# Weight sums and the last total on VectorE, with loads in another order and alternating buffers

## What was changed

Three things change. The inner weight sums and the second total of the last pass are added on VectorE, and GpSimd adds none; at the first border six of the fourteen half operands are read from the tiles of the sums instead of from DRAM. SyncE issues in another order: the x blocks of the next round ahead of the stores of the round before, the adapter block a_br a round ahead, the weight blocks and their sums one by one. The operand of A22 and the two totals alternate between buffers, and the second total is written to r_sb.

```diff
+    AT_BORDER = [(SS1, 0), (SS1, 1), (S2, 0), (S2, 1), (S3, 1), (A22, 1)]
...
+        xs2 = [xs[A22], at("xs2", 124, [P, 2, QT, P], F32R)]
+        def x_slot(u, f):
+            return xs2[u % 2] if f == A22 else xs[f]
...
+        tb_late = [at(f"tb_late{i}", 49 + 4 * i, [P, HALF, SW], F32) for i in range(2)]
+        def block_at(i, c, n):
+            return tb_late[n] if (i, c) == (0, 1) and n < B22 else tb[n]
...
             def load_total(u, m):
                 q = u % QB
-                if u > BOTH:
-                    sp.wait_ge(s_out[m], 32 * (u - BOTH))
-                else:
+                if u == BOTH:
                     for n in range(4):
-                        sp.wait_ge(s_wist[n], 16 * 2 * NF)
+                        sp.wait_ge(s_wist[n], 16 * stored(n, NF, 0))
+                elif m == 0:
+                    sp.wait_ge(s_fin[1], u - BOTH)
+                else:
+                    sp.wait_ge(s_out[0], 32 * (u - BOTH))
...
             for u in range(NU):
                 i, q = divmod(u, QB)
                 turn = q == QB - 1 and i < LAST
+                if u + 1 < NU:
+                    sp.wait_ge(s_xlo, NF * (u + 1))
+                    load_x(u + 1)
                 if 1 <= u <= BOTH:
                     store_sums(u - 1, 1)
                 if u > BOTH:
-                    for m in range(2):
-                        store_total(u - 1, m)
-                if u + 1 < NU:
-                    sp.wait_ge(s_xlo, NF * (u + 1))
-                    load_x(u + 1)
-                if u + 1 < LOWS:
-                    load_a(u + 1)
+                    store_total(u - 1, 0)
+                    load_total(u, 0)
+                    store_total(u - 1, 1)
+                    load_total(u, 1)
...
+                    if i < LAST and q in (2, 4) and k in (2, 3):
+                        store_sum(i + 1, q // 2 - 1, k - 2)
+                    if i < LAST and q in (3, 5) and k in (1, 2):
+                        store_sum(i + 1, q // 2 - 1, k + 1)
+                    if i < LAST and q in (1, 3) and k >= 3:
+                        c, n = q // 2, k - 3
+                        sp.wait_ge(s_prod, NF * u + k)
...
+                        load_block(i + 1, c, n)
                 if u < BOTH:
                     store_sums(u, 0)
+                if u + 2 < LOWS:
+                    load_a(u + 2)
...
-            sum_blocks(0, 0)                      # GpSimd
-            sum_blocks(0, 1)
-            for u in range(NU):
-                i, q = divmod(u, QB)
-                if i < LAST and q in (2, 4):
-                    sum_blocks(i + 1, q // 2 - 1)
-                if u >= BOTH:
-                    add_last(u)
...
+            def sum_block(i, c, n):               # VectorE
+                d = 2 * i + c
+                b11, b12, b22, b21 = (block_at(i, c, b)[:, :, :] for b in range(4))
+                dve.wait_ge(s_wl[n], 32 * (d + 1) + (16 if n == B22 and d else 0))
+                if n == B11:
+                    dve.wait_ge(s_wl[B12], 32 * (d + 1))
+                    ins = tt(b11, b12, b11, ALU.subtract)
...
+                ins.then_inc(s_ws, 1)
...
             def add_last(u):
...
+                first = total[u % 2][:, :, :, :]
+                tt(first, first, r_sb[u % 2][:, :, :, :], ALU.add).then_inc(s_fin[0], 1)
+            def add_second_last(u):
+                dve.wait_ge(s_fin[0], u - BOTH + 1)
+                dve.wait_ge(s_lev, 4 * (u - BOTH + 1))
+                both = total[(u + 1) % 2][:, :, :, :]
+                tt(r_sb[u % 2][:, :, :, :], both, r_sb[u % 2][:, :, :, :], ALU.add).then_inc(s_fin[1], 1)
...
                     if u >= BOTH and k == 6:
+                        add_lora_pair(u, 2)
                         add_last(u)
-                        add_lora_pair(u, 2)
                         add_lora_pair(u, 3)
+                        add_second_last(u)
...
+                    if i < LAST and (q, k) in SUM_STEPS:
+                        sum_block(i + 1, *SUM_STEPS[q, k])
...
-                        for f in {3: (A11, SS1), 4: (S2,), 5: (S4, S3), 6: (A12, A22)}.get(k, ()):
+                        for f in {3: (A11, SS1), 4: (S2, S4), 5: (S3, A12, A22)}.get(k, ()):
                             x_lo(u + 1, f)
```

More of the change, by code:

```diff
@@ L216, in half_at, with stored, sum_at @@
         return 2 * NF * i + halves_of(i).index((f, c)) + 1
+    def stored(n, i, c):
+        if i == 0:
+            return 1 if c and n in (B12, B21) else 0
+        return 2 * (i - 1) + c + (1 if n in (B12, B21) else 0)
     def half_bytes(i, f, c):
         if f not in DIRECT:
-            return 16 * (i + 1)
+            return 16 * (i + (0 if (f, c) in AT_BORDER else 1))
         return 32 * (i + 1) + (16 if (f, c) == (S4, 1) else 0)
+    def sum_at(i, c, n):
+        if i == 0:
+            return {(0, 0): 1, (1, 0): 2, (0, 1): 3, (0, 2): 4, (0, 3): 5, (1, 1): 6, (1, 2): 7, (1, 3): 8}[c, n]
+        return 4 * (2 * i + c) + n + 1
+    SUM_STEPS = {(2 + 2 * c + p, k): (c, n) for c in range(2)
+                 for p, k, n in ((0, 0, B11), (0, 1, B12), (0, 6, B22), (1, 0, B21))}
     LO_STEPS = {2: [0], 3: [1], 4: [2, 3], 5: [4], 6: [5, 6], 7: [7], 8: [8, 9], 9: [10], 10: [11, 12], 11: [13]}
@@ L508, in load_block @@
                 for jj in range(2):
-                    sp.dma_start(tb[n][:, :, jj * HW:(jj + 1) * HW], wc_d[2 * half + jj, OUTER[i], :, ks, :]
+                    sp.dma_start(block_at(i, c, n)[:, :, jj * HW:(jj + 1) * HW], wc_d[2 * half + jj, OUTER[i], :, ks, :]
                                  ).then_inc(s_wl[n], 16)
[L512 to L516, removed]
             def store_sum(i, c, n):
-                sp.wait_ge(s_ws, 4 * (2 * i + c) + n + 1)
+                sp.wait_ge(s_ws, sum_at(i, c, n))
                 sp.dma_start(wi_d[i, n, c], tb[n][:, :, :].rearrange("p k o -> p (k o)")).then_inc(s_wist[n], 16)
@@ L560, in load_total @@
                 q = u % QB
-                if u > BOTH:
-                    sp.wait_ge(s_out[m], 32 * (u - BOTH))
-                else:
-                    for n in range(4):
-                        sp.wait_ge(s_wist[n], 16 * 2 * NF)
+                if u == BOTH:
+                    for n in range(4):
+                        sp.wait_ge(s_wist[n], 16 * stored(n, NF, 0))
+                elif m == 0:
+                    sp.wait_ge(s_fin[1], u - BOTH)
+                else:
+                    sp.wait_ge(s_out[0], 32 * (u - BOTH))
                 for t in range(2):
-                    sp.dma_start(total[m][:, t, :, :].rearrange("p n o -> p (n o)"), m_d[2 + m, q, :, t, :]
+                    sp.dma_start(total[(u + m) % 2][:, t, :, :].rearrange("p n o -> p (n o)"), m_d[2 + m, q, :, t, :]
                                  ).then_inc(s_tld[m], 16)
@@ L592, in store_total @@
                 for t in range(2):
-                    sp.dma_start(out_block(u % QB, t, m, 1), total[m][:, t, :, :].rearrange("p n (c o) -> p (n c) o", c=2)
+                    src = r_sb[u % 2] if m else total[u % 2]
+                    sp.dma_start(out_block(u % QB, t, m, 1), src[:, t, :, :].rearrange("p n (c o) -> p (n c) o", c=2)
                                  ).then_inc(s_out[m], 16)
@@ L689, in _ @@
                             load_half_comb(0, A11, c)
-                    if s == 9:
+                    if s == 10:
                         sp.wait_ge(s_trq, NS * PIECES)
                         sp.wait_ge(s_btst, 16 * j)
-                        sp.wait_ge(s_wst, 16 * (HK * j + 3))
-                        for n in (B11, B12, B21):
-                            load_block(0, 0, n)
+                        sp.wait_ge(s_wst, 16 * (HK * j + 4))
+                        for n in (B11, B12):
+                            for c in range(2):
+                                load_block(0, c, n)
+                        load_block(0, 0, B21)
                     if s == 14:
@@ L723, in _ @@
                         load_last_s4([[(6, 8)], [(6, 7)]])
+                        store_sum(0, 0, B21)
+                        sp.wait_ge(s_clo, half_at(0, S2, 0))
+                        load_last_b22([[(6, 8)], [(6, 7)]])
                         sp.wait_ge(s_wa, 16)
@@ L742, in _ @@
                     load_half(g + 2, 1)
-            store_sum(0, 1, B12)
-            store_sum(0, 1, B22)
-            load_half_comb(0, S2, 1)
             sp.wait_ge(s_acc, JOBS)
             load_half_comb(0, S3, 0)
-            load_half_comb(0, S3, 1)
             for c in range(2):
                 load_half_comb(0, A12, c)
[L751 to L755, removed]
+            load_half_comb(0, A22, 0)
             for u in range(NU):
@@ L778, in _ @@
                         load_base(u + 1)
-                    if k == 3 and 2 * QB < u <= LOWS:
+                    if k == 5 and 2 * QB < u <= LOWS:
                         store_low(2 * (u - 1 - 2 * QB) + 1)
@@ L782, in _ @@
                         load_g(u + 1)
-                    if k == 1 and u >= BOTH:
```

(102 more changed lines are left out.)

75 lines of the change are left out of this document (18 added, 57 removed).

## The program it belongs to

```python
# x: (8, 512, 2048) f32, itok: (8,) adapter ids
base  = einsum('bsi,oi->bso', x, weight) + bias1
low   = einsum('bsi,bri->bsr', x, lora_a[itok])          # rank 16
delta = einsum('bsr,bor->bso', low, lora_b[itok])
h     = base + scaling[itok][:, None, None] * delta
w     = NF4[codes] * absmax                              # blocks of 64, (2048, 2048)
out   = x + einsum('bsd,od->bso', h, w) + bias2
```

## The kernel as it stood

| what | before |
|---|---|
| median of 3 runs | 2256.28 us |
| profiled execution, its own time | 2256.43 us |
| its span | 2254.6 us |
| PE busy | 2070.1 us (92%) |
| DVE busy | 1621.9 us (72%) |
| ACT busy | 886.9 us (39%) |
| POOL busy | 232.0 us (10%) |
| chain that ended last, by engine | PE 67%; DVE 12%; DMA 9%; issue 5%; SPq 3%; POOL 1%; ACT 1% |
| on that chain, loads of a_br from a_sel_d | 3% |
| on that chain, loads of xg from xc_d | 2% |

### Profiler output for the unedited kernel

How to read it: one execution, slowest core, us unless ns; L and a number is a source line. 1 busy time by engine, 2 the same in 40 slices (tenths; PEclk the granted TensorE clock), 3 DMA queues, 4 the chain that set the end, 5 groups by cost and what they waited for, 6 DMA issues and landing times.

```text
span 2254.6 us, 29358 instructions
## 1 busy us (share of the span) xinstructions
PE 2070.1 (92%) x10880; PEld 1753.2 (78%) x10880; DVE 1621.9 (72%) x2337; ACT 886.9 (39%) x1417; POOL 232.0 (10%) x119
## 2 busy tenths in 40 slices
PE   4999999999999999699899989989989989998886
PEld 4788778788877777589889888978977867876665
DVE  8998889769974653655676675676677787768775
ACT  8655555545552332433522422332242242242221
POOL 5000000000000001111011011003001201201111
PEclk8999999999999999799999999989989999999998
DMA  9688888878878887654647756767577776784565
GB/s 290 224 264 242 254 255 264 249 247 270 252 247 251 267 265 257 220 175 172 245 168 268 277 182 218 258 218 255 186 263 235 251 254 203 269 279 160 194 203 195
DMA packets 408773, 532.43 MB, mean 236 GB/s; under 512 B 23184, under 2 KB 293216, under 8 KB 408504
## 3 DMA queue, kind: packets, MB, share of 16 engines
q1 hardware_dynamic: 405320, 519.52, 70.0%
q0 software_dynamic: 3312, 11.03, 1.5%
HBM read 339.61 MB, written 191.91 MB: 236 GB/s over the span
## 4 chain that ended last, share of the span: by engine, by line
PE 67%; DVE 12%; DMA 9%; issue 5%; SPq 3%; POOL 1%; ACT 1%; DVEq 0%; POOLq 0%; ACTq 0%
PE big L1574 16%; PE big L1575 16%; PE big L1576 16%; PE big L1762 7%; PE big L1760 7%; DVE xs L1330 3%; DMA a_br<-a_sel_d 3%; DMA xg<-xc_d 2%; PE big L1589 2%; DMA comb_raw<-wc_d 2%; DVE r_sb L1408 1%; DVE comb L1298 1%; POOL total L883 1%; DMA rq<-xc_d 1%; PE big L1570 1%
## 5 line engine op out<-in xcount | busy, mean ns | idle before, releaser
L1760 PE MATMUL big<-comb,xs 128*128 128x256 f32 x1920 | 493.3, 292 | 63.3 <-DVE r_sb L1408 41.6
L1762 PE MATMUL big<-comb,xs 128*128 128x272 f32 (+1 forms) x1920 | 490.3, 295 | 0.0
L1574 PE MATMUL big<-wq,tile 128*128 128x512 f32 x1088 | 468.8, 431 | 1.9 <-DVE tile L1238 1.8
L1760 PEld LDWEIGHTS big<-comb,xs 128*128 128x128 f32 x1920 | 381.1, 199 | 72.5 <-issue 33.0
L1574 PE MATMUL big<-comb,xs 128*128 128x512 f32 x928 | 379.3, 409 | 60.4 <-DVE r_sb L1408 40.0
L1576 PE MATMUL big<-wq,tile 128*128 128x512 f32 x1088 | 427.4, 393 | 0.0
L1575 PE MATMUL big<-wq,tile 128*128 128x512 f32 x1088 | 426.2, 392 | 0.0
L1762 PEld LDWEIGHTS big<-comb,xs 128*128 128x128 f32 x1920 | 381.3, 199 | 1.5
L1575 PE MATMUL big<-comb,xs 128*128 128x512 f32 x928 | 376.4, 406 | 0.0
L1576 PE MATMUL big<-comb,xs 128*128 128x512 f32 x928 | 374.8, 404 | 0.0
L1408 DVE TENSOR_TENSOR r_sb<-big,r_sb 128x512 f32<-128x512 f32 x328 | 224.7, 686 | 149.7 <-PE big L1576 92.7
(11 more groups left out here) (128 smaller groups left out, 2485.6 us busy)
## 6 DMA issues: line engine op xcount, KB each, us to landing
raw<-in_L_cond_weight_dram SPq DMA_DIRECT2D x128, 512.0 KB, 4.5
xg<-xc_d SPq DMA_DIRECT2D x112, 512.0 KB, 4.8
xc_d<-rq SPq DMA_DIRECT2D x26, 1792.0 KB, 7.7
r_sb<-m_d SPq DMA_DIRECT2D x80, 512.0 KB, 5.9
m_d<-r_sb SPq DMA_DIRECT2D x64, 512.0 KB, 2.9
wi_d<-tb SPq DMA_DIRECT2D x56, 512.0 KB, 5.8
comb_raw<-wi_d SPq DMA_DIRECT2D x56, 512.0 KB, 8.9
tb<-wc_d SPq DMA_DIRECT2D x111, 256.0 KB, 5.6
```

Of the source, the lines that this page charges most:

```text
L1574: nc.tensor.matmul(out_ap, t_hi, m_hi, start=first, stop=False, skip_group_check=onto)
L1760: nc.tensor.matmul(big[:, bank, 0:HW], x, w[:, 0:HW], start=begin, stop=end, skip_group_check=not opens)
L1762: ins = nc.tensor.matmul(big[:, bank + 1, 0:wide], x, w[:, HW:HW + wide], start=begin, stop=end, skip_group_check=not opens)
```

## On the chip

New time over old: 0.9462, so faster.

The changed kernel takes 2132.88 us, median of three runs (2132.87 to 2133.57), against 2256.28 us before: a ratio of 0.9462, 95% interval 0.9429 to 0.9496.

The account below looks back on a forecast made before the run. The prediction took TensorE to set the time wherever its operands arrive. Savings of 45 us in the last pass, some 10 at the first border and perhaps 15 at later borders made 70 us, so 2186 us, range 2160 to 2222.

Parts of the forecast that it names:

- The sum: Whole kernel: savings in the last pass, at the first border and at the later borders together 70 us, giving 2186 us.
- The last pass: Seven rounds that follow another: requesting x ahead of the stores of both totals should save most of 6.7 us each, 45 us.
- room that VectorE gets back: Last-pass rounds: without GpSimd's addition, two slowed VectorE operations give back about 4.4 us, against about 2.3 us for the second total.
- 18 had been estimated: VectorE's busy time in a last-pass round, from about 20.3 us down to 18 us, still under 22.
- the 22.1 us that were set as its floor: Last-pass round: 92 matmuls at 0.241 us of time each take 22.1 us, where the chain showed 28.9 us.
- The middles of the passes: Ordinary pass, second half: TensorE sets the time, busy 126.50 of 130 us with 540 matmuls; no gain counted.
- The first border: TensorE idle 25 of 75 us; sums skipping DRAM and earlier loads of x and adapter block should save some 10 us.
- The adapter block, named as one of the savings: First border: its earlier load was one part of the saving of some 10 us, with no size of its own.
- The later borders: Adapter loads, 3% of the chain that ended last, leave it there: perhaps 15 us, while the weight loads stay.
- The way to the other side: VectorE waiting inside its queue costs TensorE 3 us in each of some 30 rounds, giving 2275 us; chance of slower 0.04.

## Looking back

### Why the prediction was wrong in size and right in direction

**The cause of the gain.** The kernel was held up by what stood in front of the next operand: in the last pass the request for x stood behind two stores, in the middles of passes VectorE stood behind GpSimd, or behind an adapter block that was requested late, and at the first border the weights made a trip through DRAM. The last pass gave 45.7 of the 123.2 us, and the largest single part is the request: with the x blocks again behind both stores of the last pass (the load of the first total went behind them too, but nothing waited for it), six rounds take 161.26 us instead of 128.75, and the kernel 2163.28 us instead of 2132.88. TensorE had room for all of it: between two borders it now runs without an idle stretch, 128.00 us busy of 128.00.

**The sum.** Of the 123.2 us between the two traces 70 were forecast. The middles of the passes, at nothing in the sum, gave 36.4 us, and the first border 19.8 us more than its term; the later borders gave 6.1 us less than theirs, the last pass 0.7 us more, and 2.4 us came after the last matmul.

**The last pass: right in the mechanism, lucky in the number.** 45 us were forecast for the order of the requests, and the last seven rounds lost 45.7 us (196.08 to 150.38). The order was the main part, but not all of it: putting the request back costs 32.5 us. GpSimd's addition was counted as what delays the request and as room that VectorE gets back, but its absence is a gain of its own: with the second total on GpSimd and the request still early, these rounds take 7.9 us more. VectorE is busy 19.1 us of a round of 21.46; 18 had been estimated. A round fell even under the 22.1 us that were set as its floor, since the time of a matmul was read from a stretch that held a stop: 128.00 us with 554 matmuls in the changed kernel give 21.3 us for the 92 of a round.

**The middles of the passes (passes one to six without their borders): the step that failed.** The prediction took a stretch of 130 us in an ordinary pass, 126.50 us of it busy, for TensorE at its limit, and counted no gain there; 36.4 us came from there. That stretch held a round of 25.57 us among rounds of 20.36: its 3.5 us of idle time were one stop. The time lost was larger than the idle time, since the matmuls behind a stop ran at a lower granted clock (a round of 26.38 us had 3.40 us idle, and its matmuls took 3.05 us more, with 6.83 us of it at 1.2 GHz). Two causes were shown (rounds counted from 0). Round 2 of passes two to six is long when GpSimd makes the weight sums beside VectorE: putting the sums back on GpSimd, with the new order of loads left alone, costs 26.3 us in these five rounds (the kernel 2162.52 us). Round 4 of passes three and four is long when the store of a low part (the adapter's rank-16 product) stands ahead of a burst of weight blocks in SyncE's queue, and the burst ahead of the adapter block: putting that order back, together with the low part's own steps on the engines, makes them 25.52 and 22.86 us instead of 20.2. The old queue without that store in front leaves them at 20.2 us, with GpSimd's sums or without. This gives 8.1 of the 12.7 us that the two rounds had lost; the rest stays open. The smaller long rounds 4 of passes one and two (2.35 and 1.48 us too long) weren't taken apart; with the sums of passes two to seven on GpSimd, that of pass one was 1.2 us too long.

**The first border: 10 us forecast, 29.8 us measured** (8.3 us ahead of the first matmul of round 0 and 21.5 in rounds 0 and 1). It was right that the trip through DRAM held it, and the size of that term was wrong. The idle time of 25 us of the stretch was known, and less than half was credited; the slow matmuls behind the stops had no term, nor had the trip of a single operand. In rounds 0 and 1 TensorE's idle time fell by 13.8 us (19.27 to 5.45), and its matmuls took 7.7 us less (51.37 to 43.66), at a mean granted clock of 0.93 instead of 0.79. Put back for one operand, the two trips cost 8.7 us. The adapter block, named as one of the savings, is hardly one here: deferred alone in the kernel before, it gave 2.6 us of the first two rounds and no measurable time of the kernel (ratio 0.9989, 0.9974 to 1.0005), because the x blocks of the next round then landed as late. How the rest divides between the other trips, the early loads of x and GpSimd's sums at the border stays open.

**The later borders: 15 us forecast, 8.9 us measured, and not by the loads that were named.** The adapter block was to leave the chain of these borders, and the weight loads were to stay. It came out the other way round. At the borders of passes two to four the adapter block is on the chain as before, in the kernel before (start us, us, what):

```profile
1108.52 9.61 DMA a_br<-a_sel_d
1289.70 9.71 DMA a_br<-a_sel_d
1472.36 9.84 DMA a_br<-a_sel_d
```

and in the changed one:

```profile
1072.03 8.69 DMA a_br<-a_sel_d
1240.76 8.96 DMA a_br<-a_sel_d
1413.64 8.69 DMA a_br<-a_sel_d
```

The loads of the weight operands on that chain, at the later borders, fell from 46.8 to 12.2 us (0 to 19.8 us in four other kernels with the new order). With SyncE's old order ahead of the last pass put back they are 42.8 us again, and the six borders take 14.5 us more. Against that, the border of the last pass became longer: 34.9 to 36.9 us in five executions with the new order, 33.1 and 33.3 us in two with the old one. Why was not followed up.

**The way to the other side: it did not come.** VectorE's new waits inside its queue were to cost 3 us in some 30 rounds. They cost none: the rounds that hold the weight sums take 19.93 to 20.36 us, like those that hold none.

### What to carry to other kernels

When an engine looks 97% busy over a stretch, cut the stretch into its rounds before calling it the limit: one long round in six is a stop with a cause, and here it cost its idle time and the slow matmuls behind it. In a queue that issues in order, put the load that the next round waits for ahead of the stores and bursts that nobody waits for, and look for the wait that holds the burst itself. Before moving elementwise work to GpSimd, look at what VectorE does at that moment: here its operations on two SBUF operands took about as long as GpSimd's, even one on 16 columns.

### What the runs showed of the hardware

A VectorE operation on only 16 columns took 2.19 us beside a GpSimd operation, 0.17 us without one, so a small operation paid about the price of a large one; one reading PSUM and SBUF took its usual 0.68 us. TensorE's granted clock went down with the stops: its mean was 0.87 to 0.94 in the rounds shown that held one long stop, of 3.2 to 5.5 us. It stayed at 1.00 in a round of 22.86 us with two stops of 0.98 and 1.21 us, and in one of 23.28 us with 1.28 us of idle time in short pieces. Where the clock fell it was at 1.2 GHz for a time and full again behind it.
